# The epsilon of every layer norm moved into the statistics as a third triple, in a six-layer attention kernel on eight cores

## The chip, the cores and the metric

The kernel runs on one Trainium2 chip, on all 8 of its cores at once. Each core works on one sequence of the batch and no core talks to another. The metric is device microseconds of the slowest core, lower is better.

## What is computed

For each sequence (512 tokens, 128 features) the reference computes the following, cut to what matters here.

```
x = x + attn(layernorm(x))          # layernorm: (x - m) / sqrt(v + 1e-5)
x = x + ffn(layernorm(x))

def layer(h, p):                    # six of them inside attn
    q, k = h @ wq.T + bq, h @ wk.T + bk            # 16 heads of 8
    w_avg = softmax(q k^T / sqrt(8)).mean(heads)
    new_w = softmax(w_avg + rel)
    sa = new_w @ h
    h1 = ln(h + sa, l1w, l1b)
    h2 = ln(h1, l2w, l2b)
    ff = relu(h2 @ w1.T + b1) @ w2.T + b2
    return ln(h2 + ff, l3w, l3b)
```

ffn is three gated or square products with silu and gelu, on 512 hidden features. So there are three layer norms in each of the six layers, one ahead of the first layer and one ahead of ffn.

## The kernel before

A core holds its sequence as four token tiles (i = 0 to 3) of 128 tokens by 128 features. In each layer (t = 0 to 5) the attention runs over 64 score tiles: one is 32 queries of four heads on 128 partitions against 512 keys. A score tile is made by four matmuls (`score_tile`, L1079), its row maximum is taken by VectorE (`negmax`, L661), ScalarE takes the exponential and its row sum (`ex`, L907), VectorE inverts four sums at a time (`zinv`, L666), GpSimd spreads them into weights (`rw`, L512), and TensorE sums the heads into one bank (`sum_heads`, L1098). After 16 score tiles a token tile's mean weights are complete. Then come, for this token tile: a second exponential (`ew`, L920), the turn (L1166), the relative weights (`pt`, L682), the product with h (`attend`, L966), the residual (`res`, L689), norm 1, norm 2 (no weights; their part comes later), the turn of h2a (L1185), its copy `h2t` (L923), `up` (L1202 and L966), relu (L930, for tile 3 also L789), `down` (L966), `r3` (L795), norm 3, and the next layer's keys and queries: the turn (L982), its copy `h3t` (L843), the projections (L966), `kf` and `qf` (L849, L854), three bf16 parts of each (`split_keys`, L624 to L630; `split_queries`, L481 to L487) and the laying out (`lay_keys`, L1003, copied by L859, L865 and L635). The queries' parts go by DMA to `qb`.

**The order.** Nothing schedules at run time. Every engine runs its own instructions in the order of the loop over `slots(t)`; the tables `STEPS`, `FINAL` (last layer) and `NET` (ffn) hold for each step and token tile a lag in score tiles, so that the work of token tile i lies between the score tiles of tile i+1. Tile 3 has no score tiles after it: its steps, and what is left of tile 2's, are the tail of the layer. SyncE issues nearly all DMAs in order. TensorE also has products for nothing (`keep_warm`, `WARM`, `TILE_WARM`), placed by tables.

**A norm before.** Index k names the five kinds: 0, 1, 2 for norms 1, 2, 3 of a layer, 3 for the one ahead of the layers, 4 for the one ahead of ffn. It goes so:

- `stats` (VectorE, L601) writes six numbers of a row of 128 into `bn`: two triples of count, mean and count times variance.
- for norm 1 alone, `eps_of_sum` (VectorE, L694) writes `zz` = (row sum of the weights)^2 times EPS/4: the attention output is not divided by its sum, so its epsilon is scaled instead.
- `aggr` (VectorE, L605) makes mean and variance `mv` out of `bn`.
- `spread` (VectorE) waits for `mv` and makes `veps` = variance + epsilon (L610; the epsilon is a constant, or `zz`) and, for tiles 0 and 1, `minus` = minus the mean (L612).
- `power` (GpSimd, L447) waits for `veps` and makes `rstd` = veps^-0.5.
- tiles 0 and 1: `norm` (GpSimd) makes (x + minus) * rstd (L519), times weight (L525), plus bias (L527). Tiles 2 and 3 (`i >= FAST`): VectorE makes (x - mean) * weight in `weigh_fast` (L699) while GpSimd raises to the power, and then times rstd plus bias in `norm_fast` (L706). Norm 2 of tiles 2 and 3 and the kinds 3 and 4 are one instruction, `normalize` (L615).

```
def spread(k, i, n, eps, turned=True):

    dve.wait_ge(mv_ready[k], n + 1)
    nc.vector.tensor_scalar(veps[:, k, i:i + 1], mv[:, k, i, 1:2], eps, 0.0, ALU.add, ALU.add).then_inc(veps_ready[k], 1)
    if turned:
        nc.vector.tensor_scalar(minus[:, k, i:i + 1], mv[:, k, i, 0:1], -1.0, 0.0, ALU.mult, ALU.add).then_inc(minus_ready[k], 1)
```

Ahead of layer 0 the input tiles are normed (k = 3), and the eighth score tile of layer 0 waits on VectorE for the layer's weights, whose last DMA is `row`, issued by SyncE behind the first queries.

Of the kernel before, what the change touches and what calls it, by code (L numbers as in the profile page):

```python
# [28 lines left out]
C_W2, C_B2, C_BQ, C_BK, NCOL = range(5)  # L29
UP_ROWS = 3 * CH  # L30
# [130 lines left out]
def build(nc, x, wqk, w1t, w2t, cols, rows, fw1, fw2, fh1, fh2, fw3, fcols, frow, gmat, sel, ident, lay, up_bias, up_lay, out):  # L161
# [3 lines left out]
    with ctx:  # L165
# [1137 lines left out]
```

## Time and profile before

| | |
|---|---|
| median of 3 runs | 489.83 us (489.76 to 490.46) |
| span of the profiled execution, slowest core (core 1) | 488.3 us |
| spans of the 8 cores | 482.9 to 488.3 us |
| TensorE / VectorE / ScalarE / GpSimd busy | 424.2 / 383.3 / 357.8 / 221.9 us |
| share of the span | 87% / 78% / 73% / 45% |

The page states the profiled execution's span, from the first to the last instruction of a core, and no other time of its own; the median of the runs lies 1.5 us above that span. A line of a timeline gives start, length, engine, line, operation, out<-in and, in brackets, how long the engine had been idle and who ended that. A group of instructions of one line that follow each other is merged (x4). Instructions on VectorE that don't wait overlap: the next can start before the length of the one before is over.

### The profile page before, as it was taken

What the parts mean: (1) busy time and instruction counts of PE and PEld (TensorE: products, weight loads), DVE (VectorE), ACT (ScalarE), POOL (GpSimd) and SP (SyncE); (2) the same over time, 40 slices, a digit from 0 to 9 for tenths busy, and PEclk for the clock granted to TensorE, in tenths of its full rate; (3) what the DMA queues carried; (4) which work ended last, traced back from release to release, by engine and by line L of the source; (5) the groups of instructions that cost most, each with busy time, mean ns of one, the idle gap of its engine ahead of it and who ended that gap; (6) DMA issues with size and microseconds to landing.
All of it is one profiled execution on the core that took longest, in us unless ns stands there. A gap on an engine that the chain in (4) does not pass through costs nothing.

```text
span 488.3 us, 17374 instructions; the slowest of 8 cores (482.9 to 488.3 us)
## 1 busy us (share of the span) xinstructions
PE 424.2 (87%) x6919; PEld 243.8 (50%) x6919; DVE 383.3 (78%) x1058; ACT 357.8 (73%) x989; POOL 221.9 (45%) x487
## 2 busy tenths in 40 slices
PE   6978998888998889998789998889998899979987
PEld 4623555523555523556424555434466344438876
DVE  5869985699984799885799875799974899985552
ACT  3679994599994599983699973699874799944341
POOL 4844566343565344565444465314475363551100
PEclk9989999999999999999999999999999999997999
DMA  4442500113000121000130000130021100000000
GB/s 92 140 132 65 194 9 12 27 26 82 3 15 9 26 61 45 3 18 9 28 84 18 3 19 11 27 97 3 3 85 34 26 15 3 3 1 2 1 11 12
DMA packets 26624, 17.78 MB, mean 36 GB/s; under 512 B 21784, under 2 KB 23204, under 8 KB 26160
## 3 DMA queue, kind: packets, MB, share of 16 engines
q1 hardware_dynamic: 26256, 16.61, 12.7%
q8 instruction: 55, 0.90, 0.7%
q14 instruction: 25, 0.20, 0.1%
q10 hardware_dynamic: 288, 0.07, 0.1%
HBM read 11.69 MB, written 0.26 MB: 24 GB/s over the span
## 4 chain that ended last, share of the span: by engine, by line
PE 25%; ACT 24%; DVE 21%; POOL 13%; issue 11%; DMA 3%; SPq 1%; ACTq 0%; POOLq 0%; DVEq 0%
ACT ex L907 21%; DVE negmax L661 13%; PE m L966 6%; POOL rstd L447 4%; PE mean L1098 2%; PE sc L1079 2%; PE sc L1137 2%; DMA row<-rows 2%; PE m L1137 2%; PE sc L1003 2%; DVE bn L601 1%; POOL rw L512 1%; PE m L1166 1%; PE sc L966 1%; POOL qf L483 1%
## 5 line engine op out<-in xcount | busy, mean ns | idle before, releaser
L907 ACT ACTIVATE ex<-sc,negmax 128x512 f32<-128x512 f32 x384 | 260.8, 727 | 19.3 <-DVE negmax L661 18.8
L661 DVE TENSOR_REDUCE negmax<-sc 128x1 f32<-128x512 f32 x384 | 244.6, 678 | 15.1 <-PE sc L1079 11.8
L1079 PE MATMUL sc<-kb,qb 96*32 96x512 bf16 x1536 | 137.0, 385 | 25.4 <-ACT ex L907 22.4
L1098 PE MATMUL mean<-ex,rw 128*32 128x512 f32 x768 | 101.2, 600 | 1.5 <-POOL rw L512 1.3
L1079 PEld LDWEIGHTS sc<-kb,qb 96*32 96x32 bf16 x1536 | 41.2, 95 | 106.6 <-ACT ex L907 88.0
L907 ACT ACTIVATION_READ_ACCUMULATOR ex<-sc,negmax 128x1 f32 x384 | 94.0, 245 | 0.0
L512 POOL TENSOR_TENSOR rw<-sel_sb,zinv 128x128 f32<-128x128 f32 x90 | 35.8, 398 | 122.7 <-DVE zinv L666 122.7
L447 POOL TENSOR_TENSOR rstd<-veps,nhalf 128x1 f32<-128x1 f32 x80 | 44.7, 560 | 82.0 <-DVE veps L610 81.6
L1021 PE MATMUL sc<-lay_sb 128*32 128x256 bf16 x460 | 27.1, 276 | 2.9 <-ACT ex L907 2.3
L859 ACT ACTIVATE kb<-m 96x512 bf16<-96x512 f32 x17 | 10.0, 590 | 26.0 <-PE m L1003 24.3
L1098 PEld LDWEIGHTS mean<-ex,rw 128*32 128x32 f32 x768 | 22.5, 110 | 11.9 <-POOL rw L512 4.2
L1003 PEld LDWEIGHTS m<-kp,lay_sb 128*96 128x96 bf16 x408 | 24.7, 125 | 6.9 <-POOL kf L483 4.2
L1003 PE MATMUL m<-kp,lay_sb 128*96 128x128 bf16 x408 | 27.4, 223 | 0.0
L966 PE MATMUL m<-hc,pt 128*32 128x129 f32 x768 | 25.8, 273 | 0.3 <-DVE pt L682 0.3
L1021 PEld LDWEIGHTS sc<-lay_sb 128*32 128x32 bf16 x460 | 11.4, 96 | 26.0 <-ACT ex L907 20.5
L966 PEld LDWEIGHTS m<-hc,pt 128*32 128x32 f32 x768 | 21.5, 110 | 3.5 <-DVE pt L682 1.4
L966 PE MATMUL m<-w_sb,relu 128*32 128x128 f32 x576 | 19.3, 274 | 4.0 <-ACT relu L930 4.0
L966 PE MATMUL m<-h2t,w_sb 128*32 128x128 f32 x576 | 20.1, 282 | 0.0
L966 PEld LDWEIGHTS m<-w_sb,relu 128*32 128x32 f32 x576 | 15.7, 109 | 8.5 <-ACT relu L930 7.8
L1021 PE MATMUL mean<-lay_sb 128*32 128x256 bf16 x372 | 19.1, 273 | 0.0
L666 DVE RECIPROCAL zinv<-zsum 128x4 f32<-128x4 f32 x96 | 16.2, 169 | 1.7 <-ACT ex L907 1.1
L930 ACT ACTIVATE relu<-m 128x512 f32<-128x512 f32 x18 | 11.2, 620 | 8.7 <-PE m L966 8.7
(178 smaller groups left out, 709.1 us busy)
## 6 DMA issues: line engine op xcount, KB each, us to landing
qb<-qp SPq DMA_DIRECT2D x284, 16.0 KB
row<-rows SPq DMA_DIRECT2D x6, 448.0 KB, 6.1
fh_raw<-fh SPq DMA_DIRECT2D x2, 1024.0 KB, 6.1
w_sb<-w1t SPq DMA_DIRECT2D x6, 256.0 KB, 2.9
w_sb<-w2t SPq DMA_DIRECT2D x6, 256.0 KB, 3.7
g_sb<-gmat SPq DMA_DIRECT2D x1, 1024.0 KB, 7.2
wqk_sb<-wqk SPq DMA_DIRECT2D x1, 640.0 KB, 4.5
lay_sb<-lay SPq DMA_DIRECT2D x1, 576.0 KB, 5.8
```

What stands on the lines that cost most here:

```text
L447: nc.gpsimd.tensor_tensor(rstd[:, k, i:i + 1], veps[:, k, i:i + 1], nhalf[:, :], ALU.pow).then_inc(rstd_ready[k], 1)
L512: nc.gpsimd.tensor_tensor(rw[:, c:c + ZB, :], sel_sb[:, :].unsqueeze(1).broadcast_to([P, ZB, QS]), zinv[:, c:c + ZB].unsqueeze(2).broadcas ...
L661: nc.vector.tensor_reduce(negmax[:, s % RT:s % RT + 1], sc[s % NS][:, :], AX, ALU.max, negate=True).then_inc(max_ready, 1)
L666: nc.vector.reciprocal(zinv[:, s % RT:s % RT + ZB], zsum[:, s % RT:s % RT + ZB]).then_inc(zinv_ready, 1)
L907: nc.scalar.activation(ex[:, s % ET, :], sc[s % NS][:, :], ACT.Exp, bias=negmax[:, c:c + 1], accum_out=zsum[:, c:c + 1]).then_inc(exp_read ...
L930: nc.scalar.activation(relu[:, b % 2, 0:end, :].rearrange("p c s -> p (c s)"), psum[bank][:, 0:end * P], ACT.Relu) \
L966: ins = nc.tensor.matmul(dst[n * QS:n * QS + QS], lhsT[:, n * QS:n * QS + QS], rhs, start=start, stop=stop)
L1003: ins = nc.tensor.matmul(psum[bank][0:2 * ROWS, tokens(pair)], lay_sb[:, part, first + pair, :], kp[:, i, part, :], start=(part == 0 and p ...
L1021: nc.tensor.matmul(bank[h * QS:h * QS + QS, 0:S // 2], entries[:, 0:QS], entries[:, 0:S // 2], start=True, stop=True)
L1079: ins = nc.tensor.matmul(sc[s % NS][h * QS:h * QS + QS, :], qb[t % 2][:, h % 2, 2 * g + h // 2, q0:q0 + QS], kb[t % 2][:, 2 * g + h // 2, ...
L1098: ins = nc.tensor.matmul(mean[n * QS:(n + 1) * QS, :], rw[:, s % RT, :], ex[:, s % ET, :], start=(g == 0), stop=(g == NG - 1))
L1137: ins = nc.tensor.matmul(psum[bank][:, 0:HB], w[stage][:, k, tokens(c)], z[:, k, part], start=(k == 0 and n == 0), stop=(k == CH - 1 and n ...
```

## The change

`bn` is widened from 6 to 9 numbers for each norm: a third triple with count 0, mean 0 and third number EPS * 128. Aggregated with the others, it adds EPS to the variance and nothing to the mean. So `mv` holds the variance with its epsilon, and `veps`, `minus`, `zz` and their semaphores are gone: 80 instructions of L610 and 36 of L612, all on VectorE. GpSimd's power reads `mv`, and its norm subtracts the mean from `mv` where it added `minus`. For norm 1, `eps_of_sum` writes the third number of the triple (times 128), and the aggregation waits for it. At the start VectorE sets the triples by two memsets of 40 and 20 numbers a partition, ahead of its memset of `qb`. `spread1` and `spread3` stay in the tables under the names `weigh1` and `weigh3`, with the same lags, for `weigh_fast`; `spread2` and `spread_y` go. All other steps keep their places.

```diff
+BN_EPS = 8
...
-        bn = sb("bn", [P, 5, NT, 6])
+        bn = sb("bn", [P, 5, NT, BN_EPS + 1])
...
-                gp.wait_ge(veps_ready[k], n + 1)
-                nc.gpsimd.tensor_tensor(rstd[:, k, i:i + 1], veps[:, k, i:i + 1], nhalf[:, :], ALU.pow).then_inc(rstd_ready[k], 1)
+                gp.wait_ge(mv_ready[k], n + 1)
+                nc.gpsimd.tensor_tensor(rstd[:, k, i:i + 1], mv[:, k, i, 1:2], nhalf[:, :], ALU.pow).then_inc(rstd_ready[k], 1)
...
-                gp.wait_ge(minus_ready[k], t * FAST + i + 1)
                 gp.wait_ge(rstd_ready[k], t * NT + i + 1)
-                nc.gpsimd.tensor_scalar(mid[:, i, :], src, minus[:, k, i:i + 1], rstd[:, k, i:i + 1], ALU.add, ALU.mult) \
+                nc.gpsimd.tensor_scalar(mid[:, i, :], src, mv[:, k, i, 0:1], rstd[:, k, i:i + 1], ALU.subtract, ALU.mult) \
...
+            nc.vector.memset(bn[:, :, :, 6:BN_EPS], 0.0).then_inc(eps_ready, 1)
+            nc.vector.memset(bn[:, :, :, BN_EPS:BN_EPS + 1], EPS * P).then_inc(eps_ready, 1)
...
-                nc.vector.bn_stats(bn[:, k, i, :], src).then_inc(bn_ready[k], 1)
+                nc.vector.bn_stats(bn[:, k, i, 0:6], src).then_inc(bn_ready[k], 1)
...
-            def spread(k, i, n, eps, turned=True):
...
+                if i == 0:
+                    dve.wait_ge(eps_ready, 2)
                 aggr(3, i, i)
-            for i in range(NT):
-                spread(3, i, i, EPS, False)
...
-                nc.vector.tensor_scalar(zz[:, i:i + 1], res[:, i, E:E + 1], res[:, i, E:E + 1], EPS / 4, ALU.mult, ALU.mult).then_inc(zz_ready, 1)
+                nc.vector.tensor_scalar(bn[:, 0, i, BN_EPS:BN_EPS + 1], res[:, i, E:E + 1], res[:, i, E:E + 1], EPS * P / 4, ALU.mult, ALU.mult) \
+                    .then_inc(zz_ready, 1)
...
                     for i in due("aggr1", t, slot):
+                        dve.wait_ge(zz_ready, t * NT + i + 1)
                         aggr(0, i, t * NT + i)
-                    for i in due("spread1", t, slot):
-                        dve.wait_ge(zz_ready, t * NT + i + 1)
-                        spread(0, i, t * NT + i, zz[:, i:i + 1], i < FAST)
+                    for i in due("weigh1", t, slot):
                         if i >= FAST:
                             weigh_fast(t1, res[:, i, 0:E], 0, t, i, R_W1, t1_ready)
```

The rows below show VectorE's order at two places. The first is norm 1 of token tile 0, which lies between score tiles (`bn<-res` of L601 are the statistics, `zz` the scaled epsilon). Before:

```order
L689 SCALAR_TENSOR_TENSOR res<-hc,m 128x129 [waits sa_ready]
L661 TENSOR_REDUCE negmax<-sc 128x1 [waits scores_ready]
L601 BN_STATS bn<-res 128x6 [waits res_ready]
L694 TENSOR_SCALAR zz<-res 128x1
L605 BN_AGGR mv<-bn 128x2 [waits bn_ready0]
L661 TENSOR_REDUCE negmax<-sc 128x1 [waits scores_ready] x2
L610 TENSOR_SCALAR veps<-mv,zz 128x1 [waits mv_ready0,zz_ready]
L612 TENSOR_SCALAR minus<-mv 128x1
L661 TENSOR_REDUCE negmax<-sc 128x1 [waits scores_ready]
```

And with the change:

```order
L681 SCALAR_TENSOR_TENSOR res<-hc,m 128x129 [waits sa_ready]
L653 TENSOR_REDUCE negmax<-sc 128x1 [waits scores_ready]
L600 BN_STATS bn<-res 128x6 [waits res_ready]
L686 TENSOR_SCALAR bn<-res 128x1
L604 BN_AGGR mv<-bn 128x2 [waits bn_ready0,zz_ready]
L653 TENSOR_REDUCE negmax<-sc 128x1 [waits scores_ready] x3
```

The two small instructions between the maxima are gone, and the aggregation waits for one more semaphore, with the maxima queued behind it.

The second place is the end of a layer's tail, norm 3 of token tile 3. Before:

```order
L795 TENSOR_TENSOR r<-sc,h 128x128 [waits h2_ready,down_ready]
L601 BN_STATS bn<-r 128x6 [waits added]
L605 BN_AGGR mv<-bn 128x2 [waits bn_ready2]
L610 TENSOR_SCALAR veps<-mv 128x1 [waits mv_ready2]
L699 SCALAR_TENSOR_TENSOR t<-r,mv,row 128x128 [waits mv_ready2]
L706 SCALAR_TENSOR_TENSOR hc<-t,rstd,row 128x128 [waits t3_ready_fast,rstd_ready2]
```

And with the change:

```order
L785 TENSOR_TENSOR r<-sc,h 128x128 [waits h2_ready,down_ready]
L600 BN_STATS bn<-r 128x6 [waits added]
L604 BN_AGGR mv<-bn 128x2 [waits bn_ready2]
L692 SCALAR_TENSOR_TENSOR t<-r,mv,row 128x128 [waits mv_ready2]
L699 SCALAR_TENSOR_TENSOR hc<-t,rstd,row 128x128 [waits t3_ready_fast,rstd_ready2]
```

One instruction with a wait is gone between the aggregation and the power that GpSimd takes of its result; the rest stands as it was.

## Rows read from the trace of the kernel before

**Rows 1.** Spans and granted TensorE clock of all cores.
```profile
core 1: 488.3 us, clock 0.990
core 2: 482.9 us, clock 1.000
```
**Rows 2.** Busy time by stretch, core 1: us, PE, PEld, DVE, ACT, POOL, PEclk, DMA.
```profile
94.78:166.44 71.66, 62.86 (x1101) 33.88 (x1096) 58.91 (x160) 56.71 (x160) 34.84 (x78) 1.00 0.11 27
```
**Rows 3.** Instructions by source line: times of one in ns, min/median/max.
```profile
L605 DVE BATCH_NORM_AGGREGATE mv<-bn x80: 148/182/183, 5.9 to 459.9; 128x2 f32<-128x6 f32 x80
L601 DVE BATCH_NORM_STATS2 bn<-res x24: 265/294/296, 44.1 to 437.2; 128x6 f32<-128x128 f32 x24
```
**Rows 4.** Timeline, layer 1, norm 1 of tile 0 between score tiles.
```profile
116.02 0.20 DVE L694 TENSOR_SCALAR zz<-res 128x1 f32<-128x1 f32 x1
116.14 0.18 DVE L605 BATCH_NORM_AGGREGATE mv<-bn 128x2 f32<-128x6 f32 x1
116.23 1.26 DVE L661 TENSOR_REDUCE negmax<-sc 128x1 f32<-128x512 f32 x2
116.93 0.69 ACT L907 ACTIVATE ex<-sc,negmax 128x512 f32<-128x512 f32 x1
```
**Rows 5.** Timeline, layer 1, norm 1 of tile 1 and what follows from it.
```profile
128.04 0.18 DVE L605 BATCH_NORM_AGGREGATE mv<-bn 128x2 f32<-128x6 f32 x1
129.00 0.55 POOL L447 TENSOR_TENSOR rstd<-veps,nhalf 128x1 f32<-128x1 f32 x1 [0.76 <-DVE veps L610]
133.87 0.28 ACT L843 ACTIVATE h3t<-m 128x128 f32<-128x128 f32 x1 [0.20 <-PE m L982]
```
**Rows 6.** Timeline, layer 1, norm 1 of tile 2 and GpSimd's queue behind it.
```profile
141.78 0.18 DVE L605 BATCH_NORM_AGGREGATE mv<-bn 128x2 f32<-128x6 f32 x1
142.37 0.59 POOL L447 TENSOR_TENSOR rstd<-veps,nhalf 128x1 f32<-128x1 f32 x1 [0.22 <-DVE veps L610]
146.56 0.66 ACT L920 ACTIVATE ew<-mean 128x256 f32<-128x256 f32 x2
147.01 0.33 PE L982 MATMUL m<-id_sb,hc 128*128 128x128 f32 x1 [0.58 <-POOL hc L527]
```
**Rows 7.** Timeline, layer 1, the tail: norm 3 of tiles 2 and 3.
```profile
149.62 0.46 ACT L923 ACTIVATE h2t<-m,col 128x128 f32<-128x128 f32 x1 [0.72 <-PE m L1185]
150.22 0.37 PE L1202 MATMUL m<-up_lay_sb,up_parts 12*128 12x512 bf16 x1 [0.42 <-ACT h2t L923]
...
155.53 0.45 ACT L923 ACTIVATE h2t<-sc,col 128x128 f32<-128x128 f32 x1
155.99 0.33 PE L982 MATMUL m<-id_sb,hc 128*128 128x128 f32 x1 [0.55 <-DVE hc L706]
156.25 0.28 PE L1202 MATMUL sc<-up_lay_sb,up_parts 12*128 12x256 bf16 x1
...
160.32 0.18 DVE L605 BATCH_NORM_AGGREGATE mv<-bn 128x2 f32<-128x6 f32 x1
160.54 0.15 DVE L610 TENSOR_SCALAR veps<-mv 128x1 f32<-128x1 f32 x1
160.77 0.59 POOL L447 TENSOR_TENSOR rstd<-veps,nhalf 128x1 f32<-128x1 f32 x1 [2.84 <-DVE veps L610]
```
**Rows 8.** Timeline of the start, norms ahead of layer 0 and the wait for `row`.
```profile
5.87 0.36 DVE L605 BATCH_NORM_AGGREGATE mv<-bn 128x2 f32<-128x6 f32 x4
6.42 2.11 POOL L447 TENSOR_TENSOR rstd<-veps,nhalf 128x1 f32<-128x1 f32 x4 [3.78 <-DVE veps L610]
27.39 1.29 DVE L661 TENSOR_REDUCE negmax<-sc 128x1 f32<-128x512 f32 x2 [2.62 <-DMA row<-rows]
```
**Rows 9.** Timeline, last layer, norm 3 of tile 1 ahead of ffn.
```profile
430.87 0.58 POOL L447 TENSOR_TENSOR rstd<-veps,nhalf 128x1 f32<-128x1 f32 x1 [0.19 <-DVE veps L610]
```
**Rows 10.** Busy time by stretch, core 1, columns as in rows 2.
```profile
28.00:32.00 4.00, 2.73 (x20) 0.73 (x24) 3.79 (x9) 3.88 (x11) 1.10 (x3) 0.67 0.64 182
440.00:444.00 4.00, 3.30 (x25) 2.85 (x17) 2.04 (x6) 1.43 (x3) 0.41 (x1) 0.50 0.00 0
```

More of the change, by code:

```diff
@@ L68 @@
     "relu_high": (23.3, 31.1, 87.5, 28.2), "down": (29.7, 26.9, 37, 30.7), "add": (34.7, 29, 40.5, 36),
-    "stats3": (39.9, 29.9, 40.6, 38.3), "aggr3": (40.5, 30.8, 41.2, 40.1), "spread3": (41.9, 30.9, 41.7, 42.4),
+    "stats3": (39.9, 29.9, 40.6, 38.3), "aggr3": (40.5, 30.8, 41.2, 40.1), "weigh3": (41.9, 30.9, 41.7, 42.4),
     "power3": (38.8, 32.5, 45, 73.2), "norm3": (43.1, 33.1, 53, 44),
@@ L101 @@
     "join": ("DVE", -0.6, 40.7, 6.3, 2), "stats_y": ("DVE", 1.6, 43, 5, 2), "aggr_y": ("DVE", 2.4, 44.2, 5.6, 2),
-    "spread_y": ("DVE", 3, 47.1, 5, 2), "power_y": ("POOL", 8.7, 140.6, 1, 2), "norm_y": ("DVE", 10.9, 54.9, 0.1, 2),
+    "power_y": ("POOL", 8.7, 140.6, 1, 2), "norm_y": ("DVE", 10.9, 54.9, 0.1, 2),
     "turn_y": ("PE", 7.2, 46.7, 0.1, 1), "high_y": ("ACT", 9.3, 89.8, 0.1, 1), "low_y": ("DVE", 15.7, 81.6, 5.1, 1),
@@ L225, in build @@
         res = sb("res", [P, NT, E + 1])
-        zz = sb("zz", [P, NT])
-        bn = sb("bn", [P, 5, NT, 6])
+        bn = sb("bn", [P, 5, NT, BN_EPS + 1])
         mv = sb("mv", [P, 5, NT, 2])
         rstd = sb("rstd", [P, 5, NT])
-        minus, veps = sb("minus", [P, 5, NT]), sb("veps", [P, 5, NT])
         nhalf = sb("nhalf", [P, 1])
@@ L279, in build @@
         zeroed = [sem(f"zeroed{i}") for i in range(2)]
-        ones_ready, scaled_wq = sem("ones_ready"), sem("scaled_wq")
+        ones_ready, scaled_wq, eps_ready = sem("ones_ready"), sem("scaled_wq"), sem("eps_ready")
         rb_ready = sem("rb_ready")
@@ L288, in build @@
         res_ready, zz_ready = sem("res_ready"), sem("zz_ready")
-        bn_ready, mv_ready, rstd_ready, minus_ready, veps_ready = ([sem(f"{n}{k}") for k in range(5)] for n in
-                                                       ("bn_ready", "mv_ready", "rstd_ready", "minus_ready", "veps_ready"))
+        bn_ready, mv_ready, rstd_ready = ([sem(f"{n}{k}") for k in range(5)] for n in ("bn_ready", "mv_ready", "rstd_ready"))
         t1_ready, t1w_ready, h1_ready = ([sem(f"{n}_{k}") for k in ("slow", "fast")] for n in ("t1_ready", "t1w_ready", "h1_ready"))
@@ L605, in aggr @@
                 nc.vector.bn_aggr(mv[:, k, i, :], bn[:, k, i, :]).then_inc(mv_ready[k], 1)
-            def spread(k, i, n, eps, turned=True):
-                dve.wait_ge(mv_ready[k], n + 1)
-                nc.vector.tensor_scalar(veps[:, k, i:i + 1], mv[:, k, i, 1:2], eps, 0.0, ALU.add, ALU.add).then_inc(veps_ready[k], 1)
-                if turned:
-                    nc.vector.tensor_scalar(minus[:, k, i:i + 1], mv[:, k, i, 0:1], -1.0, 0.0, ALU.mult, ALU.add).then_inc(minus_ready[k], 1)
             def normalize(dst, src, k, i):
@@ L777, in _ @@
                         aggr(1, i, t * NT + i)
-                    for i in due("spread2", t, slot):
-                        spread(1, i, t * NT + i, EPS, i < FAST)
                     for i in due("norm2", t, slot):
@@ L800, in _ @@
                         aggr(2, i, t * NT + i)
-                    for i in due("spread3", t, slot):
-                        spread(2, i, t * NT + i, EPS, i < FAST)
+                    for i in due("weigh3", t, slot):
                         if i >= FAST:
@@ L821, in _ @@
                         aggr(4, half * PB + n, half * PB + n)
-                    for half, n in net_due("spread_y", t, slot):
-                        spread(4, half * PB + n, half * PB + n, EPS, False)
                     for half, n in net_due("norm_y", t, slot):
```

10 rows, old and new, of tables (FINAL, STEPS) are left out of this document.

## The prediction

> **What bounds the kernel now.** I read the spans of the cores first: the slowest, core 1, takes 488.3 us at a mean clock of 0.990, and core 2, at full clock, 482.9 [rows 1]. The median of the runs is 489.83 us, 1.5 above the profiled span; I take these 1.5 us as unchanged and count all terms against the span. Then the stretches: layer 1 takes 71.66 us, and in it no engine is busy all the time: TensorE 62.86, VectorE 58.91, ScalarE 56.71, GpSimd 34.84 [rows 2]. So a layer is bound by chains from engine to engine. It has two parts: up to about 145 the score loop, where ScalarE's exponentials follow VectorE's maxima, and from there to 166.4 the tail, where the norms of tiles 2 and 3 stand in line with matmuls. The other layers up to layer 4 repeat this one (71.66 to 71.72 us each, of which one row stands here), and I count it five times (layers 0 to 4); the last layer and the start I count apart.
>
> The question for each removed instruction is then: is somebody at the end of the chain waiting for it. The waits of GpSimd's power on `veps` show it: it waits 0.76 us at 129.00 [rows 5], 0.22 at 142.37 [rows 6] and 2.84 at 160.77 [rows 7].
>
> **What a norm saves by itself.** On a norm that nothing delays, the aggregation runs from 160.32 to 160.50, `veps` starts 0.04 later, ends at 160.69, and the power starts 0.08 after that [rows 7]. Without `veps` the power starts 0.08 after the aggregation, at 160.58: **0.19 us earlier**. Where VectorE's queue is what counts, such an instruction costs less than its 0.15, since the next one starts before its end: four aggregations of 0.18 take 0.36, so 0.06 each behind the first [rows 8], and behind `zz` the next starts after 0.12 [rows 4].
>
> **What is added.** The aggregation reads 9 numbers instead of 6, and no row shows that. One bound: the statistics take 294 ns over 128 numbers where the aggregation takes 182 over 6 [rows 3], 0.9 ns a number, so 3 ns more. The other bound: all of its 182 ns grow with the triples, by a half, 91 ns more. A gain I exclude, it reads more. I take 3 ns, because `veps`, on one number, already takes 0.15 us [rows 7]: nearly all of such an instruction is fixed. At the VectorE rate that the Trainium skill gives (VectorE: DVE Perf Modes, section on mode 1x, one result a cycle at 0.96 GHz) an estimate would be 3 ns as well.
>
> For norm 1 the aggregation also waits for the scaled epsilon. Now it starts at 116.14, while `zz` runs from 116.02 to 116.22 [rows 4]. It would start 0.03 after that end, like `veps` after the aggregation above: at 116.25, **0.11 us later**, and the maxima queue behind it. The Trainium skill says (VectorE: DVE Perf Modes, section The DRAIN you can't avoid) that the next instruction waits for the pipe to empty anyway, so that semaphores between VectorE instructions cost nothing extra; "Minimize op count, not sems" is its rule. By that rule the 0.11 would be nothing and the gain of a layer 0.68 in place of 0.57, the whole 485.9. Here the row decides: the aggregation starts 0.08 us before `zz` ends [rows 4], which a wait forbids.
>
> **One layer, term by term.**
> - Tile 0, norm 1: VectorE is full here and ScalarE's exponential of 116.93 waits for the maximum that starts at 116.23 [rows 4]. The wait for `zz` delays that by 0.11. Removing `veps` and `minus`, two maxima later, comes too late to give it back, since ScalarE then runs at its own pace. **Loss 0.11.**
> - Tile 1, norm 1: the aggregation ends at 128.22, and the power starts only at 129.00, because `veps` stands in VectorE's queue behind a maximum [rows 5]. With the change it starts at 128.22 + 0.11 + 0.08 = 128.41, 0.59 earlier. GpSimd's queue runs from there to tile 0's norm 3, whose result, turned by TensorE, ScalarE lacks for 0.20 us at 133.87, between two exponentials [rows 5]. The 0.59 covers the 0.20; after that ScalarE is late by itself. **Gain 0.20.**
> - Tile 2, norm 1: the power moves from 142.37 to 141.96 + 0.11 + 0.08 = 142.15, 0.22 earlier, GpSimd being free then (it had idled just 0.22) [rows 6]. Its queue is full up to tile 1's norm 3, for which TensorE waits 0.58 until 147.01 [rows 6]. Next late is `ew`: its first half starts at 146.56, ends about 0.33 later (half of 0.66), and TensorE, 0.14 after ScalarE (149.62 + 0.46 to 150.22 [rows 7]), could not take it up before 147.03; in the trace it does so behind the turn of 147.01, so part of the 0.22 is cut off. I let three quarters through. **Gain 0.16.**
> - Tile 2, norm 3: `hc` comes 0.19 earlier, and TensorE's turn at 155.99, which had idled 0.55 for it, too; `up` of tile 3 stands behind it at 156.25 [rows 7]. Next late is `h2t` of tile 3, which ends at 155.98; with the same 0.14 from ScalarE to TensorE, `up` can't start before 156.12 [rows 7]. **Gain 0.13.**
> - Tile 3, norm 3: nothing else runs beside this norm (GpSimd idled 2.84 us), and the next layer's last keys hang on it [rows 7]. **Gain 0.19.**
>
> I cost the rest at nothing. `minus` is read by GpSimd well after it is ready. Norms 1 and 2 of tile 3 also get 0.2 us shorter each, but what follows them on TensorE waits behind tile 2's work; if that cover were gone they would give up to 0.4 more. Norm 2 of tiles 0 and 1 lies beside score tiles.
>
> Sum of a layer: -0.11 + 0.20 + 0.16 + 0.13 + 0.19 = 0.57; five of them **2.85 us**.
>
> **Start.** The first aggregation starts at 5.87 and ends at 6.05; the power starts at 6.42 behind four aggregations and the first `veps` [rows 8]. It would start at 6.14, **0.28 earlier**, and four powers in a row, the projections, the first queries and with them the issue of the `row` DMA follow, for which VectorE idles 2.62 us until 27.39 [rows 8]. The two memsets (a few tenths of a us at most) end before the last input tiles have come. The wait for them costs nothing for the same reason.
>
> **Last layer.** Here other tables hold, and `zz` is not followed by its aggregation at once for tiles 0 to 2, so the 0.11 does not arise there. Norm 3 of tile 1 stands on the chain, its power waited 0.19 for `veps` [rows 9], and up to the norm ahead of ffn a second `veps` goes; against that `ew` of tile 3 and TensorE are close behind. I take **0.3**. From 436 on TensorE's ffn products are the chain and no norm is.
>
> Sum: 2.85 + 0.28 + 0.3 = **3.4 us**. 489.83 - 3.4 = **486.4 us**.
>
> **Rivals.**
> 1. *The aggregation grows by its triples.* Five aggregations of a layer stand on the terms above. At 91 ns more each, a layer loses 0.45 of its 0.57, and with start and end the gain falls by 2.5 to 0.9: 488.9 us. For it: no row shows nine numbers. Against it: so much of 182 ns is fixed [rows 3].
> 2. *The aggregation becomes slow; the other side.* The mechanism is the same instruction at the same five places, with a third triple of count zero that takes a way through the program of its own. It decides from 0.57 / 5 = 0.11 us more on each. At twice its length (182 ns more) a layer loses 0.91 - 0.57 = 0.34 us; five of these 1.7, and start and end 0.6 - 0.2 - 0.2 = 0.2 gained: 491.3 us. Nothing in the trace speaks for it but that the form is new.
> 3. *TensorE's clock.* In core 1 the granted clock fell to 0.67 in 28 to 32, behind the wait for `row`, and to 0.50 (1.2 of 2.4 GHz) in 440 to 444, after the thin stretch ahead of ffn [rows 10]. Core 2, without them, is 5.4 us shorter [rows 1], so about 2.7 us for each. The tables of products for nothing were laid out for the old gaps, and a shift of some tenths can bring one more low stretch on the slowest core: 486.4 + 2.7 = 489.1; or take one away: 483.7. The Trainium skill (TensorE: Matmul & The Clock Gate, Part 1) says that the throttled state is the default and that activity releases it; the shorter gaps of this change would by it help rather than harm, and rows 10 agree in that the clock fell behind waits.
> 4. *More of it counts.* If VectorE's queue bounds the score loop more than I read, each of the 18 removed instructions of a layer (12 `veps`, 6 `minus`) gives its 0.06 to 0.12, in all 1.3 us instead of 0.57 (4 at 0.12, 14 at 0.06). Half of that extra is 2 us: 484.4. For it: VectorE shows no idle time at 116 and 128 [rows 4, 5]. Against it: nor does ScalarE for most of the loop.
> 5. *Nothing carries over.* The tables hold lags tuned to the old lengths, each gain meets the next wait, and it stays at 489.5. Against it: the last term has no cover at all, so even then some 1 us should remain.
>
> **Chances.** Forecast, 485.3 to 487.6: 0.60. Rival 1: 0.08. Rival 2: 0.06. Rival 3: 0.10, mostly upward. Rival 4: 0.10. Rival 5: 0.06. Under 484.2 lies the far half of rivals 3 and 4, over 489.2 rival 2, half of 5 and a little of 3; that leaves out about 0.15. A measurement of this kernel can tell 0.2%, 1 us, from no change. Faster by more than that (under 488.85): the forecast, rival 4, half of rival 1 and half of 3 or more, a bit of 5: 0.81. Within it 0.10, slower 0.09.
>
> **What would show it.** Right: in the trace after, the power starts 0.08 us after the aggregation at 160.5; the start of layer 2 minus that of layer 1 is about 71.1 instead of 71.66 us; the aggregation stays within 182 to 190 ns; `ex` near 116.93 comes about 0.1 later in its layer; the power of tile 1's norm 1 comes some 0.6 earlier and the 0.20 at `h3t` is gone; the first power is at 6.14. Wrong: an aggregation over 0.25 us, layers as long as before in spite of an earlier power, or one more stretch of clock 0.5 on the slowest core.

## The result and the profile after

The changed kernel takes 488.75 us (median of 20 runs, 486.98 to 490.91) beside 491.16 us of the kernel before in the same comparison. The ratio is 0.9953, with a 95% interval of 0.9940 to 0.9965: **faster by 2.3 us, between 1.7 and 2.9** (each end of the ratio taken off 491.16). Forecast were 3.4. In some executions the cores of one die run at a lower granted clock and the time is some per cent longer; all times and ratios below leave these out, and only the 505.5 us that a later expectation names still has two of them in it. The profiled execution has 487.54 us and a span of 485.8 us on its slowest core, now core 2. I read core 1 below, since the rows of before are of that core. First the spans and clocks of cores 1 and 2, answering to [rows 1]:

```profile
core 1: 483.9 us, clock 0.996
core 2: 485.8 us, clock 0.989
```

Busy time in layer 1, answering to [rows 2]:

```profile
94.38:165.71 71.33, 62.97 (x1101) 33.87 (x1097) 58.10 (x142) 56.55 (x160) 36.81 (x78) 1.00 0.10 27
```

VectorE has the 18 instructions fewer (142 in place of 160), but lost only 0.81 us of busy time, and **GpSimd, which lost none of its 78, has 1.97 us more**. The layer is 0.33 us shorter here; over four layers and all eight cores the mean went from 71.67 to 71.43, 0.24 less.

GpSimd's 2 us are in one line. By source line, with times of one in ns (min/median/max), in the changed kernel:

```profile
L604 DVE BATCH_NORM_AGGREGATE mv<-bn x80: 151/195/197, 5.7 to 455.4; 128x2 f32<-128x9 f32 x80
L516 POOL TENSOR_SCALAR t<-res,mv,rstd x12: 792/797/798, 45.3 to 416.0; 128x128 f32<-128x128 f32 x12
L516 POOL TENSOR_SCALAR h2a<-h,mv,rstd x12: 794/797/802, 50.1 to 419.8; 128x128 f32<-128x128 f32 x12
```

And the same operation in the kernel before:

```profile
L519 POOL TENSOR_SCALAR t<-res,minus,rstd x12: 441/447/448, 46.8 to 417.5; 128x128 f32<-128x128 f32 x12
```

The aggregation costs 13 ns more (182 to 195), inside the forecast's bounds of 3 and 91, but beyond the 182 to 190 ns that it gave as a sign of being right. The normalisation on GpSimd, which the diff turned from "add `minus`" to "subtract the mean in `mv`", went from 447 to 797 ns. It runs six times a layer, 6 x 0.35 = 2.1 us. The kernel before did have GpSimd subtract, in another instruction: `tensor_tensor` with two full tiles, at 428 ns, no slower than a multiplication or an addition of this kind (456 ns). By source line (busy us, mean ns of one):

```profile
L483 POOL TENSOR_TENSOR qf<-qf,qp 128x128 f32<-128x128 f32 x24 | 10.3, 428 | 1.9
```

So the nearest row would have priced a subtraction at nothing; what is slow is the form with two pointers (one number a partition each) that subtracts and then multiplies.

**Tile 0, norm 1**, after, answering to [rows 4] (timeline: start, duration):

```profile
115.60 0.20 DVE L686 TENSOR_SCALAR bn<-res 128x1 f32<-128x1 f32 x1
115.83 0.20 DVE L604 BATCH_NORM_AGGREGATE mv<-bn 128x2 f32<-128x9 f32 x1
116.62 0.69 ACT L894 ACTIVATE ex<-sc,negmax 128x512 f32<-128x512 f32 x1 [0.19 <-DVE negmax L653]
```

The scaled epsilon starts 0.23 us ahead of the aggregation where before it was 0.12: the 0.11 of the wait. Counted from VectorE's `kb` that opens the layer (at 93.91 before, 93.51 after) the exponential went from 23.02 to 23.11, 0.09 later.

**From tile 1's norm 1 to tile 0's norm 3.** This is where the sum went wrong. The timeline after, answering to [rows 5]:

```profile
127.81 0.20 DVE L604 BATCH_NORM_AGGREGATE mv<-bn 128x2 f32<-128x9 f32 x1
128.08 0.56 POOL L445 TENSOR_TENSOR rstd<-mv,nhalf 128x1 f32<-128x1 f32 x1 [0.19 <-DVE mv L604]
128.75 0.80 POOL L516 TENSOR_SCALAR t<-res,mv,rstd 128x128 f32<-128x128 f32 x1
...
131.24 0.80 POOL L516 TENSOR_SCALAR t<-r,mv,rstd 128x128 f32<-128x128 f32 x1
...
133.16 0.33 PE L969 MATMUL m<-id_sb,hc 128*128 128x128 f32 x1 [0.78 <-POOL hc L524]
133.53 0.28 ACT L830 ACTIVATE h3t<-m 128x128 f32<-128x128 f32 x1 [0.26 <-PE m L969]
```

The two operations of GpSimd and the turn in the kernel before:

```profile
129.72 0.45 POOL L519 TENSOR_SCALAR t<-res,minus,rstd 128x128 f32<-128x128 f32 x1 [0.18 <-POOL rstd L447]
131.93 0.45 POOL L519 TENSOR_SCALAR t<-r,minus,rstd 128x128 f32<-128x128 f32 x1 [0.18 <-POOL rstd L447]
133.50 0.33 PE L982 MATMUL m<-id_sb,hc 128*128 128x128 f32 x1 [0.72 <-POOL hc L527]
```

In layer time the power starts at 34.57 instead of 35.09: 0.52 earlier, near the 0.59 of the forecast. Then two subtractions in GpSimd's queue cost 0.35 more each; each gives back 0.05, since it starts 0.67 us behind its power in place of 0.72. -0.52 + 0.70 - 0.10 = +0.08, and the turn of tile 0 is measured 0.06 later, at 39.65 in place of 39.59. The wait at `h3t` is 0.26 instead of gone. **Tile 2's norm 1** ends the same way, answering to [rows 6]:

```profile
141.83 0.56 POOL L445 TENSOR_TENSOR rstd<-mv,nhalf 128x1 f32<-128x1 f32 x1
144.72 0.85 POOL L516 TENSOR_SCALAR t<-r,mv,rstd 128x128 f32<-128x128 f32 x1
146.70 0.33 PE L969 MATMUL m<-id_sb,hc 128*128 128x128 f32 x1 [0.62 <-POOL hc L524]
```

The power is 0.14 earlier (48.32 for 48.46) and not 0.22, since GpSimd is busy with `rw` (L510, 141.41 to 141.81) until just before it; tile 1's turn is 0.09 later (53.19 for 53.10). **The tail**, whose norm 3 VectorE makes, kept its terms, answering to [rows 7]:

```profile
155.48 0.33 PE L969 MATMUL m<-id_sb,hc 128*128 128x128 f32 x1 [0.34 <-DVE hc L699]
155.74 0.28 PE L1189 MATMUL sc<-up_lay_sb,up_parts 12*128 12x256 bf16 x1
159.81 0.20 DVE L604 BATCH_NORM_AGGREGATE mv<-bn 128x2 f32<-128x9 f32 x1
160.08 0.55 POOL L445 TENSOR_TENSOR rstd<-mv,nhalf 128x1 f32<-128x1 f32 x1 [2.68 <-DVE mv L604]
161.07 0.33 PE L969 MATMUL sc<-id_sb,hc 128*128 128x128 f32 x1 [0.29 <-DVE hc L699]
```

TensorE's waits fell from 0.55 to 0.34 and, at tile 3's turn (161.80 before), from 0.50 to 0.29. The power starts 0.07 after the aggregation's end (159.81 + 0.20 to 160.08).

### The profile page after: what moved, and what is told of

The parts are those of the page before. It is cut to its first block, busy times and chain, and to the rows that moved or that the text cites. A ratio compares the mean times of both kernels' runs of the same rounds, so it can differ in the third digit from the quotient of the medians.

```text
span 485.8 us, 17225 instructions; the slowest of 8 cores (481.3 to 485.8 us)
## 1 busy us (share of the span) xinstructions
PE 424.1 (87%) x6919; PEld 241.9 (50%) x6919; DVE 377.5 (78%) x944; ACT 357.1 (74%) x989; POOL 234.9 (48%) x487
## 4 chain that ended last, share of the span: by engine, by line
PE 25%; ACT 23%; POOL 19%; DVE 17%; issue 12%; DMA 3%; SPq 1%; ACTq 0%; POOLq 0%; DVEq 0%
ACT ex L894 19%; DVE negmax L653 10%; PE m L953 6%; POOL rstd L445 4%; PE mean L1085 3%; POOL t L516 3%; PE sc L1066 3%; DMA row<-rows 2%; PE sc L1124 2%; PE m L1124 2%; POOL rw L510 2%; PE sc L990 2%; POOL t L522 2%; PE m L1153 1%; POOL h L532 1%
## 5 line engine op out<-in xcount | busy, mean ns | idle before, releaser
L1066 PE MATMUL sc<-kb,qb 96*32 96x512 bf16 x1536 | 139.4, 388 | 24.2 <-ACT ex L894 21.0
L510 POOL TENSOR_TENSOR rw<-sel_sb,zinv 128x128 f32<-128x128 f32 x90 | 36.0, 400 | 124.4 <-DVE zinv L658 123.6
L894 ACT ACTIVATION_READ_ACCUMULATOR ex<-sc,negmax 128x1 f32 x384 | 95.3, 248 | 0.0
L445 POOL TENSOR_TENSOR rstd<-mv,nhalf 128x1 f32<-128x1 f32 x80 | 44.3, 555 | 65.0 <-DVE mv L604 64.0
```

Of the source, the lines that this page charges most:

```text
L445: nc.gpsimd.tensor_tensor(rstd[:, k, i:i + 1], mv[:, k, i, 1:2], nhalf[:, :], ALU.pow).then_inc(rstd_ready[k], 1)
L510: nc.gpsimd.tensor_tensor(rw[:, c:c + ZB, :], sel_sb[:, :].unsqueeze(1).broadcast_to([P, ZB, QS]), zinv[:, c:c + ZB].unsqueeze(2).broadcas ...
L894: nc.scalar.activation(ex[:, s % ET, :], sc[s % NS][:, :], ACT.Exp, bias=negmax[:, c:c + 1], accum_out=zsum[:, c:c + 1]).then_inc(exp_read ...
L1066: ins = nc.tensor.matmul(sc[s % NS][h * QS:h * QS + QS, :], qb[t % 2][:, h % 2, 2 * g + h // 2, q0:q0 + QS], kb[t % 2][:, 2 * g + h // 2, ...
```

## The experiments

There are twelve experiments. Ratios are to the kernel before, on the same chip; "the last part" is the time from VectorE's `kb` ahead of the last layer to the end of the core, 105.4 to 105.7 us before in six of the eight cores and 107.7 and 107.9 in two.

**1. Add in place of subtract, with minus.** The changed kernel, but VectorE makes `minus` at the old places and GpSimd adds it.

```
+ def turn(k, i, n):
+     dve.wait_ge(mv_ready[k], n + 1)
+     nc.vector.tensor_scalar(minus[:, k, i:i+1], mv[:, k, i, 0:1], -1.0, 0.0, ALU.mult, ALU.add).then_inc(minus_ready[k], 1)
- tensor_scalar(mid[:, i, :], src, mv[:, k, i, 0:1], rstd[...], ALU.subtract, ALU.mult)
+ tensor_scalar(mid[:, i, :], src, minus[:, k, i:i+1], rstd[...], ALU.add, ALU.mult)
```

> The changed kernel with one part undone: VectorE makes minus again (36 instructions, at the old places of spread for tiles 0 and 1) and GpSimd adds it; the third triple stays and veps stays gone. Theory A (GpSimd's subtract form, 0.80 us against 0.45, ate the gain of tile 1's norm 1 and of tile 2's norm 1): the form is back at 0.45 us, h3t of tile 0 no longer waits 0.26 us, and a layer falls from 71.43 to about 71.1 us; the whole 1.5 to 2 us faster than the changed kernel, ratio to before about 0.991 to 0.992. Rival B (the missing gain was never there, GpSimd's longer form is hidden behind its idle time): layers stay at 71.4 or lose 0.05 by the added minus, ratio 0.995 to 0.996.

Measured: ratio 0.9917 (0.9895 to 0.9938), 486.48 us. Layers of 70.9 us (mean of layers 1 to 4), and TensorE's wait for tile 0's norm 3 down to 0.19 us (timeline, the turns of tiles 0 and 1 in layer 1):

```profile
128.62 0.33 PE L983 MATMUL m<-id_sb,hc 128*128 128x128 f32 x1 [0.19 <-POOL hc L526]
142.48 0.33 PE L983 MATMUL m<-id_sb,hc 128*128 128x128 f32 x1 [0.45 <-POOL hc L526]
```

So the eps part (the third triple, and no `veps` and `zz`) alone is worth 0.8 us a layer (71.67 to 70.9), more than the 0.57 forecast for both parts, and the minus part takes 0.5 back.

**2. The operation or the operand.** The changed kernel with `ALU.add` in place of `ALU.subtract`, the operand still `mv`; it adds the mean, so the values are others.

```
- tensor_scalar(mid[:, i, :], src, mv[:, k, i, 0:1], rstd[...], ALU.subtract, ALU.mult)
+ tensor_scalar(mid[:, i, :], src, mv[:, k, i, 0:1], rstd[...], ALU.add, ALU.mult)
```

> The changed kernel with GpSimd adding the mean from mv where it should subtract it, so that the norms of tiles 0 and 1 of all layers give other values; instructions, operands and waits are the same. If the operation subtract is what is slow, the form takes 0.45 us and a layer about 71.1 us. If reading the mean out of mv (every second number) is what is slow, it stays at 0.80 us and 71.43 us.

Measured: 0.9889 (0.9864 to 0.9913), layers of 70.8 to 70.9, and by source line

```profile
L516 POOL TENSOR_SCALAR t<-res,mv,rstd x12: 441/447/448, 44.9 to 412.9; 128x128 f32<-128x128 f32 x12
```

Reading the mean out of `mv` costs nothing; subtract in place of add costs 350 ns in this form. No run tried it with another second operation than the multiplication.

**3. The minus part alone.** The kernel before, with the subtraction from `mv` and without `minus`; `veps` and `zz` stay.

```
- tensor_scalar(mid[:, i, :], src, minus[...], rstd[...], ALU.add, ALU.mult)
+ tensor_scalar(mid[:, i, :], src, mv[:, k, i, 0:1], rstd[...], ALU.subtract, ALU.mult)
```

> The kernel before with that part of the change alone: GpSimd subtracts the mean from mv, minus is gone, veps stays, no third triple. Theory A: the form takes 0.80 us, 36 of them; GpSimd's queues to tile 0's and tile 1's norm 3 are on the chain, so a layer gets 0.3 to 0.6 us longer than 71.66 (two or three forms of 0.35 behind each other, less what minus gives back), the whole 2 to 3 us slower than before, ratio 1.004 to 1.006. Rival B (hidden): a layer 0.1 shorter for the six minus gone, ratio 0.999.

Measured: 1.0288 (1.0261 to 1.0316), 504.5 us. My expectation was far too low: a layer takes 74.7 us in three of the four on core 1 and 73.1 in the fourth, where I had asked for a few tenths. The turn of tile 0 in layer 1:

```profile
132.86 0.33 PE L979 MATMUL m<-id_sb,hc 128*128 128x128 f32 x1 [1.38 <-POOL hc L526]
```

The stretch around it (columns as in [rows 2]; the granted clock is the third number from the right) shows something that my sums lacked:

```profile
132.00:136.00 4.00, 3.14 (x29) 1.47 (x33) 1.74 (x6) 2.41 (x8) 2.76 (x6) 0.64 0.01 4
134.00:135.00 1.00, 1.00 (x8) 0.19 (x4) 0.48 (x1) 0.84 (x4) 0.95 (x2) 0.50 0.06 16
```

And in the kernel before:

```profile
132.00:136.00 4.00, 2.97 (x49) 1.35 (x45) 3.28 (x11) 3.80 (x13) 3.00 (x7) 1.00 0.02 4
```

TensorE waits 1.38 us in place of 0.72, and the granted clock, 1.00 there in the kernel before, is 0.64 on the mean of these four us, since it is down at 0.50 (1.2 of 2.4 GHz) for a part of them. In layer 4, the one of 73.1 us, TensorE waits just as long and the clock holds:

```profile
356.95 0.33 PE L979 MATMUL m<-id_sb,hc 128*128 128x128 f32 x1 [1.37 <-POOL hc L526]
356.00:360.00 4.00, 3.04 (x45) 1.71 (x46) 2.53 (x7) 3.15 (x10) 2.86 (x6) 1.00 0.02 4
```

Each of the eight cores has one such layer among the four. So the same wait goes with a low clock in three layers and without one in the fourth, and the low clock costs 1.6 us a layer (74.7 against 73.1). What decides between the two, these traces do not show.

Even at full clock this kernel loses 1.4 us a layer, where the same subtraction costs 0.5 on top of the eps part. Up to tile 0's turn the difference can be followed. From the power of tile 1's norm 1 to that turn two subtractions cost 0.58 us in this kernel (4.50 to 5.08) and 0.59 between experiment 1 and the changed kernel (4.49 to 5.08). But here that power itself comes 0.50 later in the layer than before (35.59 for 35.09), and in the changed kernel not (34.57, 34.60 in experiment 1). The first wait that is new lies in tile 0's norm 1. In experiment 3 `rw` (the softmax weights) stands behind it in GpSimd's queue, and TensorE's sum over the heads waits 0.23 us for it (first two lines); before (third line) and in the changed kernel (fourth) it does not wait:

```profile
118.50 0.40 POOL L512 TENSOR_TENSOR rw<-sel_sb,zinv 128x128 f32<-128x128 f32 x1
118.95 1.06 PE L1095 MATMUL mean<-ex,rw 128*32 128x512 f32 x8 [0.23 <-POOL rw L512]
119.89 0.40 POOL L512 TENSOR_TENSOR rw<-sel_sb,zinv 128x128 f32<-128x128 f32 x1
118.59 0.40 POOL L510 TENSOR_TENSOR rw<-sel_sb,zinv 128x128 f32<-128x128 f32 x1
```

In layer time `rw` starts at 25.98 before, at 26.31 here and at 25.08 in the changed kernel. There the power of tile 0's norm 1 no longer waits for `veps`, which stood behind two maxima in VectorE's queue, and starts at 22.59 in place of 23.78. The prediction gave that norm no gain; it is what hides the first subtraction there.

**4. The operand again, from the other side.** The kernel before with `ALU.subtract` of `minus`, other values.

```
- tensor_scalar(mid[:, i, :], src, minus[...], rstd[...], ALU.add, ALU.mult)
+ tensor_scalar(mid[:, i, :], src, minus[...], rstd[...], ALU.subtract, ALU.mult)
```

> The kernel before with GpSimd subtracting minus where it added it (so it adds the mean; values of the norms of tiles 0 and 1 are others). Only the operation differs. If the operation is slow: 0.80 us for L519. If the operand mv is: 0.45 us.

Measured in one run: 508.65 us, and 797 ns for each, with the operand of before:

```profile
L519 POOL TENSOR_SCALAR t<-res,minus,rstd x12: 791/797/797, 46.3 to 430.3; 128x128 f32<-128x128 f32 x12
```

**5. The order of epsilon and statistics.** Experiment 1 with the scaled epsilon made ahead of the statistics.

```
+ eps_of_sum(t, i)
  stats(res[:, i, 0:E], 0, i)
- eps_of_sum(t, i)
```

> The kernel with minus kept, and the scaled square of the exp sum (`zz`, written into the third triple) now made ahead of the residual's bn_stats in place of behind it, so that the aggregation finds it written. Theory of the prediction (an aggregation that waits for an operation just ahead of it on its own engine starts 0.11 later): the aggregation of norm 1 starts some 0.12 us after the statistics begin to end in place of 0.23, tile 0's attention statistics give power 0.1 us earlier, and a layer is 0 to 0.1 us shorter than with minus kept (70.85 to 70.75-70.85), ratio 0.989 to 0.992. Rival (the wait costs nothing, since VectorE drains between any two dependent instructions): the spacing is the same as with minus kept, and so is the layer.

Measured: 0.9901 (0.9880 to 0.9922), not to be told from experiment 1, but the layers are 71.0 to 71.1 us, some 0.1 longer. The expectation missed, as the timeline shows:

```profile
114.25 0.20 DVE L693 TENSOR_SCALAR bn<-res 128x1 f32<-128x1 f32 x1
114.37 0.28 DVE L602 BATCH_NORM_STATS2 bn<-res 128x6 f32<-128x128 f32 x1
114.75 0.20 DVE L606 BATCH_NORM_AGGREGATE mv<-bn 128x2 f32<-128x9 f32 x1
```

The aggregation now stands right behind the statistics, which it needs as well, and waits 0.10 past their end. From the first of the three to the aggregation it takes 0.50 us, 0.43 in the other order (111.44 to 111.87 in experiment 1), and 0.32 before, where `zz` filled the gap and nobody waited for it. So the wait for the operation just ahead costs time in either order: the aggregation starts 0.03 past the end of the scaled epsilon when that stands last, and 0.10 past the end of the statistics when they do.

**6. Does the aggregation grow by triples.** Two more triples of count zero, in one run.

```
- bn = sb("bn", [P, 5, NT, BN_EPS + 1])
+ bn = sb("bn", [P, 5, NT, BN_EPS + 7])
```

> The changed kernel with two more triples of count zero in each aggregation (15 numbers in place of 9); the result is the same in exact arithmetic. If an aggregation's time grows by each triple, as 182 to 195 ns from 6 to 9 numbers suggests (13 ns a triple), it takes about 221 ns; if the 13 ns came with the layout of the tile and not with the triples, it stays near 195. The first theory makes a layer 0 to 0.1 us longer than 71.4.

Measured, by source line:

```profile
L605 DVE BATCH_NORM_AGGREGATE mv<-bn x80: 164/222/224, 5.0 to 455.5; 128x2 f32<-128x15 f32 x80
```

182, 195 and 222 ns for 6, 9 and 15 numbers: 13 ns for each triple. The layers are 71.5 to 71.6 us, 0.13 longer on the mean than the changed kernel's 71.43 for 27 ns more in each aggregation.

**7. The clock by itself.** Experiment 3, with eight products ahead of TensorE's wait.

```
  for i in due("turn3", t, slot):
+     if i == 0:
+         held = banks_of(t + 1, i)[1]
+         bank_read(held)
+         for _ in range(8): warm_product(psum[held])
      pe.wait_ge(*normed(t, i))
```

> The kernel before with GpSimd subtracting the mean (the one of 505.5 us), and with eight products of 128 x 256 on TensorE ahead of its wait for tile 0's norm 3, into the bank that the turn writes next; their results are overwritten. They take no time from the path if they end before the norm does. Theory: that kernel's 3.0 us a layer are 0.5 to 1.0 us of later norms and some 2 us of a lower clock after TensorE's idle stretch. Then the clock stays at 1.00 in the stretch behind the turn of tile 0, a layer is 72.2 to 72.8 us in place of 74.7, and the whole is 492 to 496 us (ratio 1.003 to 1.012). Rival: the 3.0 us are waits behind the slower GpSimd alone, the low clock being only an effect of them: then a layer stays above 74.

Measured: 1.0151 (1.0128 to 1.0175), 498.2 us, layers of 73.0 to 73.2 (mean of a core). The rival, over 74, is out; time and layer lie a little above what I expected, since the later norms cost 1.4 and not 0.5 to 1.0. The turn comes when it did in experiment 3 (40.61 us into the layer for 40.67), and the clock holds (busy time by stretch):

```profile
132.00:136.00 4.00, 3.33 (x41) 1.36 (x33) 4.00 (x13) 3.45 (x10) 3.57 (x8) 1.00 0.01 2
136.00:140.00 4.00, 3.99 (x54) 1.99 (x58) 2.30 (x6) 3.69 (x12) 1.92 (x4) 1.00 0.02 4
```

So of the 3.0 us a layer of experiment 3 on core 1, 1.65 (74.7 to 73.05) were the clock, as its own layer of 73.1 us says too, and 1.4 the later norms: 1.02 up to tile 0's turn, 0.34 more up to tile 1's.

**8. Which subtraction matters.** The changed kernel with `minus` in norm 3 of tiles 0 and 1 alone.

```
- tensor_scalar(mid[:, i, :], src, mv[:, k, i, 0:1], rstd[...], ALU.subtract, ALU.mult)
+ tensor_scalar(mid[:, i, :], src, minus[:, k, i:i+1] if k == 2 else mv[:, k, i, 0:1], rstd[...],
+               ALU.add if k == 2 else ALU.subtract, ALU.mult)
```

> The changed kernel with minus kept (made by VectorE, added by GpSimd at 447 ns) in norm 3 of tiles 0 and 1 alone; norms 1 and 2 subtract the mean from mv at about 800 ns. If the path of the layer's start goes by tile 0's norm 3, TensorE's wait for it falls from 0.78 us by up to 0.35 (of the 0.59 that minus everywhere took away), and a layer is 71.1 to 71.25 us; if norm 1's subtractions delay it as much (GpSimd's queue carries them over), the wait stays over 0.6 and the layer near 71.4. Ratio 0.992 to 0.995.

Measured: 0.9920 (0.9894 to 0.9945), layers of 70.9, as with `minus` everywhere. The turns of tiles 0 and 1:

```profile
131.85 0.33 PE L983 MATMUL m<-id_sb,hc 128*128 128x128 f32 x1 [0.49 <-POOL hc L528]
145.16 0.33 PE L983 MATMUL m<-id_sb,hc 128*128 128x128 f32 x1 [0.39 <-POOL hc L528]
```

The waits fell by 0.29 and 0.23, together 0.52, and the layer by 0.5. The 24 subtractions of norms 1 and 2, and the 24 instructions for `minus` on VectorE that they save, make no measurable difference. TensorE's wait for tile 0's norm 3 falls to 0.19 with `minus` in norms 1 and 2 too, but the layer does not follow; what ends it then I did not find.

**9 and 10. The last part.** The changed kernel had a last part of 104.8 to 105.2 us on all cores, and experiment 2 on six; the others had 105.3 or more on every core. Experiment 9 is the changed kernel once more, on another chip; experiment 10 is experiment 8 with the subtraction also in norm 3 of the last layer.

```
- gp.wait_ge(minus_ready[k], ...) if k == 2
+ gp.wait_ge(minus_ready[k], ...) if k == 2 and t < D - 1
```

> The changed kernel unchanged, on another chip, beside the kernel with minus in norm 3. Two questions. Its layers should again be 71.4 us on every core (71.67 before). From the last layer's first keys to the end it took 104.8 to 105.2 us, 105.5 in every kernel with minus kept, and the products of 128 x 256 at its end 280 ns in place of 282. If that belongs to the run or the chip, this run shows 105.5 and 282 and the ratio is 0.995 to 0.998; if it belongs to the kernel, it shows 104.9 and 280 again and the ratio is 0.994 to 0.9965.

> The changed kernel with minus kept in norm 3 of tiles 0 and 1 of layers 0 to 4, and with the subtraction everywhere else, the last layer among it. The layers should be 70.9 us as with minus in norm 3 of all layers, and the last part 105.5 us too if its 104.9 in the changed kernel was the run's: ratio 0.990 to 0.993 and no measurable difference to that kernel. If the 104.9 is the kernel's, it is 0.6 us shorter still: 0.989 to 0.991.

Measured: experiment 9 gave 0.9955 (0.9940 to 0.9970), layers of 71.4 to 71.5 and a last part of 104.8 to 105.1 on all eight cores. It belongs to the kernel. Experiment 10 gave 0.9925 (0.9908 to 0.9942) and 105.4 to 105.7: not the instructions of the last layer make it.

**11 and 12. Where the tiles lie.** Without `minus`, `veps` and `zz`, and with a wider `bn`, every tile declared behind them lies elsewhere. Experiment 11 adds one unused tile to the changed kernel, experiment 12 one to experiment 8.

```
  rstd = sb("rstd", [P, 5, NT])
+ spare = sb("spare", [P, 24])      (40 in experiment 12)
  nhalf = sb("nhalf", [P, 1])
```

> The changed kernel with one unused tile of 24 numbers a partition in front of `nhalf`, so that t1, relu, fw_hi, fh_hi and all that comes behind lie 96 bytes further on, as far as in the kernels with minus kept; not one instruction differs. If the 104.9 us of the changed kernel's last part (105.5 in the others) hang on where the tiles lie, it is 105.4 to 105.6 us here and the products of 128 x 256 take 282 to 283 ns; if on the instructions, 104.9 and 280 as before. The layers stay at 71.4 either way.

> The kernel with minus in norm 3 alone, with an unused tile of 40 numbers a partition, so that what comes behind lies 256 bytes further on than in the changed kernel. If the places matter, and by their rest at 256 bytes, its last part is 104.9 to 105.1 us and its layers 70.9: ratio 0.989 to 0.991, the fastest of the kernels that compute the reference. Otherwise it is 105.5 as without the tile, ratio 0.992.

Measured: in experiment 11 the layers stay at 71.4, the last part is 105.4 to 105.5 in six cores, 107.0 and 107.7 in two, and the ratio 0.9986 (0.9963 to 1.0010). In experiment 12 the last part is 104.9 to 105.2 in seven cores and 106.6 in one, ratio 0.9898 (0.9878 to 0.9917), 486.4 us. The groups by line show the products of the net at the end (busy us, mean ns of one), in the changed kernel:

```profile
L1124 PE MATMUL mean<-hid_hi,fh_lo 128*128 128x256 f32 x8 | 2.2, 280 | 0.0
```

In experiment 11:

```profile
L1125 PE MATMUL mean<-hid_hi,fh_lo 128*128 128x256 f32 x8 | 2.3, 283 | 0.0
```

In experiment 12:

```profile
L1139 PE MATMUL mean<-hid_hi,fh_lo 128*128 128x256 f32 x8 | 2.2, 280 | 0.0
```

Not one instruction differs between the changed kernel and experiment 11; a shift by 96 bytes makes the last part 0.6 us longer and the products 3 ns. Its ratio can't be told from 1: over all cores and runs of its comparison the mean span fell by 1.3 us (486.85 to 485.54), where in experiment 9, without the unused tile, it fell by 2.1. The intervals of the two ratios overlap a little, so beyond the 0.6 us of the last part it is not settled how much of the gain hangs on where the tiles happen to lie. Which tile is the one, and at what addresses it is slow, stays open. Experiment 12 has the lowest ratio of the kernels that compute the reference; the intervals of experiments 1, 5, 8 and 10 overlap its own, so it is not shown to be faster than those.

## Why the prediction was right or wrong

It had the sign, and its range held the result: 0.9953 of 489.83 is 487.5 us, 1.1 above the 486.4 forecast and within 484.2 to 489.2. The median as measured, 488.75, is within it too, but outside the 485.3 to 487.6 that had a chance of 0.60. The gain was 2.3 us in place of 3.4, and it is so near only because errors of both signs met: a layer gained 0.24 and not 0.57, and some 0.4 us came by luck from where the tiles lie.

- **The step that failed** is the sentence at the end of the layer's terms that cost "the rest at nothing": "`minus` is read by GpSimd well after it is ready". I asked when the operand is ready, and never what the other operation costs on GpSimd. The trace of before has no row of that engine subtracting with a pointer, and its row of a subtraction without one (428 ns) would have said that it costs nothing, so it was a price to be bounded from both sides. Measured: 797 ns for 447, six times a layer; with `minus` added as before (experiment 1) a layer takes 70.9 us in place of 71.43. The two subtractions of norm 3 are enough for that (experiment 8).
- **Tile 1, norm 1 (gain 0.20):** the mechanism was right (power 0.52 earlier, 0.59 forecast), but two subtractions behind it took it back: tile 0's turn is 0.06 later. In experiment 1, without them, it is 0.50 earlier.
- **Tile 2, norm 1 (gain 0.16):** GpSimd was not free as I had read, so the power came 0.14 earlier in place of 0.22; one subtraction cost 0.35, tile 1's turn is 0.09 later. In experiment 1 it is 0.15 earlier (52.95 into the layer for 53.10).
- **Tile 2, norm 3 (0.13) and tile 3, norm 3 (0.19)** held: from tile 1's turn to tile 2's the layer gained 0.20 (8.98 us to 8.78), from there to tile 3's 0.22 (5.81 to 5.59).
- **Tile 0, norm 1 (loss 0.11)** held: 0.11 at the aggregation, 0.09 at the exponential. What it left out is that the power of this norm starts 1.19 us earlier, which nobody waits for by itself but which hides a subtraction (experiment 3). The rule of the Trainium skill (VectorE: DVE Perf Modes, section The DRAIN you can't avoid) that semaphores between VectorE instructions cost nothing extra did not hold in this place: 0.23 us from start to start with the wait, 0.12 without, for the same 0.20 us instruction.
- **The aggregation** took 13 ns more, not 3. It grows by the triple, as rival 1 said (experiment 6), but at a seventh of its 91 ns; rival 2 is out. Five times 10 ns more than forecast is 0.05 a layer.
- **The start (0.28)** can't be seen. The first power starts at 6.00 on core 1 after and 6.42 before, but over the eight cores it scatters by 1.5 us with the arrival of the inputs in both kernels, and the end of the wait for `row` by some 3 us.
- **The last layer (0.3)** gave 0.2: the net's first product starts 56.9 us into it before and 56.7 after.
- **What no step foresaw** is the shift of the tiles: on undisturbed cores the last part shrank from 105.5 to about 104.9, 0.2 of it by the norms and some 0.4 behind the net's first product (48.6 to 48.2 us), with products of 280 ns in place of 282 to 283. In experiment 11, with the same instructions, it is 48.8. This part of the gain was luck.

The sum on undisturbed cores is 5 x 0.24 = 1.2 (layer 0 counted like the others, since its own start scatters too much), and 0.6 in the last part: 1.8 of the 2.3 us. The rest stays open. It is not in the slowest core alone: in the runs of experiment 9 the mean span of all cores fell by 2.1 us (486.46 to 484.36) and that of the slowest core by 2.2 (488.82 to 486.62). Before, two of eight cores had a stretch at a clock of 0.50 [rows 10] and a last part 2.2 us longer, after in none of the sixteen cores of two profiles. That looks like rival 3 on its good side; but experiment 11 has such a core again (clock 0.50 in 444 to 448, span 491.0) and experiment 12 a core with a longer last part at full clock in these stretches, so I can't say that the change itself drove them out.

Rival 3's price of 2.7 us a stretch was misread. Of the 5.4 us between cores 1 and 2, 2.0 are the end of the wait for `row` (27.39 on core 1 [rows 8], 25.42 on core 2). From there to layer 1 core 1 took 1.1 us more (66.52 for 65.40), and in the last part 2.2.

Rival 4 looked too high for both parts together; without the subtraction a layer gains 0.8 instead of 0.57, so there was something in it: the sum of terms was too careful for the eps part by 0.2 a layer. Rival 5 is out, the gains of norm 3 in the tail came through whole.

## What to carry to other kernels

An edit that only swaps an add for a subtract, or reads another operand, is a new instruction form: look for a row of that very form on that engine before it is costed at nothing (a subtraction in another instruction would have misled here), and where there is none, bound it by the whole length of the instruction. Try the two halves of a change apart, since they need not add up: here the one alone was 0.8% faster, the other 2.9% slower, and both together 0.5% faster. The earlier norms hid a part of the slower form, and TensorE's wait stayed at 0.78 us, where the clock held, in place of 1.38, where in most layers it did not. And when a tile is taken away or made wider, the ones behind it move: a padded twin of the kernel shows what of the difference is the move.

## What was not expected of the hardware

- GpSimd's `tensor_scalar` of 128 x 128 f32 with two pointers: 447 ns with add and multiply, 797 with subtract and multiply, whichever tile the operand is in. Its `tensor_tensor` of the same size takes 428 ns with subtract.
- VectorE's aggregation: 182, 195, 222 ns for 2, 3 and 5 triples of numbers.
- TensorE's wait of 1.38 us ahead of tile 0's turn went with a granted clock of 0.64 in the four us around it, in three of four layers of core 1 in experiment 3, at a price of 1.6 us a layer; in the fourth a wait of 1.37 left it at 1.00. With waits of 0.72 and 0.78 at the same place it stayed at 1.00 in the stretches shown.
- The same products of 128 x 256 took 280 or 283 ns, by where the tiles lay, 96 bytes further or not, and the last part of the kernel 104.9 or 105.5 us.
